# The maxima row of an attention step is made two key tiles earlier

## The diff under test

The first eight of a step's 64 maxima (MAX_LEAD) are made in tiles 14 and 15 of the step two before it, the other 56 in tiles 0 to 13 of the step just before it, and the transpose comes in tile 14. VectorE does the first of the eight between the reduction to `max_q` and the split of the row, and the other seven behind the split. Bank 7 serves the transpose and the third bank of the ring. TensorE's loop over the steps of a group is unrolled, and its waits for query and key loads stand at the start of each step, for the step two ahead.

```diff
--- before.py
+++ after.py
@@ -64,6 +64,7 @@
 SEARCH_BITS, SEARCH_ROUNDS = 5, 6
 V_RING = 5
 MAX_RING = 3
+MAX_LEAD = 8
 
 
 def build(nc, x, emb, norm_w, w_in, conv_w, conv_b, x_proj, dt_w, dt_b, a_log, d_skip, w_out, ffn, consts, out):
@@ -1001,12 +1002,19 @@
                     dve.scalar_tensor_tensor(qk_left[:, ck(c)], bn(item % 8, CH), scale, qk_part[t][:, 0, ck(c)],
                                              ALU.mult, ALU.subtract).then_inc(f_qk_left, 1)
 
-            def max_dve(step):
-                for m in range(HG * 4 * 4):
+            def max_part_dve(step, ms):
+                for m in ms:
                     dve.wait_ge(f_mscore, step * (HG * 4 * 4) + (m + 1))
                     dve.tensor_reduce(max_part[:, m // 4, m % 4:m % 4 + 1], bank[:, 5 + m % MAX_RING, :], AX_X, ALU.max).then_inc(f_mred, 1)
+
+            def max_dve(step, later):
+
+                max_part_dve(step, range(MAX_LEAD, HG * 4 * 4))
                 dve.wait_ge(f_mred, (step + 1) * (HG * 4 * 4))
                 dve.tensor_reduce(max_q[:], max_part[:], AX_X, ALU.max).then_inc(f_mx, 1)
+                if later:
+                    dve.wait_ge(f_mx, step + 1)
+                    max_part_dve(step + 1, range(1))
                 dve.wait_ge(f_mxt, step + 1)
                 dve.wait_ge(f_qrow, step * 48)
                 turned = bank[0:HG * 4, 7, 0:P]
@@ -1017,20 +1025,24 @@
                 dve.tensor_copy(max_row[:, 1, :], max_left).then_inc(f_max_part, 1)
                 dve.wait_ge(f_max_part, step * 3 + 4)
                 dve.tensor_tensor(max_row[:, 2, :], max_left, max_row[:, 1, :], ALU.subtract).then_inc(f_mxrow, 1)
+                if later:
+                    max_part_dve(step + 1, range(1, MAX_LEAD))
 
             def take_o(step, g, c):
                 dve.wait_ge(f_pv, (step + 1) * KT + PV0)
                 dve.tensor_scalar(xa[:, g, bass.ds(c * CK, CK)], bank[:, 4, :], 1.0, None, ALU.mult).then_inc(f_attn, 1)
-            max_dve(0)
+            max_part_dve(0, range(MAX_LEAD))
+            max_dve(0, True)
             for t in range(4):
                 dve.wait_ge(f_qk_store[t], 16 * len(PAIRS))
             for g in range(NG):
-                with dve.Fori(0, NC - 1) as c:
-                    max_dve(c + (g * NC + 1))
+                whole = NC if g < NG - 1 else NC - 2
+                with dve.Fori(0, whole) as c:
+                    max_dve(c + (g * NC + 1), True)
                     take_o(c + g * NC, g, c)
-                if g < NG - 1:
-                    max_dve((g + 1) * NC)
-                take_o(g * NC + NC - 1, g, NC - 1)
+            max_dve(NG * NC - 1, False)
+            take_o(NG * NC - 2, NG - 1, NC - 2)
+            take_o(NG * NC - 1, NG - 1, NC - 1)
 
             for g in range(NG):
                 dve.wait_ge(f_sums, g + 1)
@@ -1378,14 +1390,15 @@
                                     start=kt == 0, stop=kt == KT - 1, tile_position=(0, 32 * h), skip_group_check=True)
                 ins.then_inc(f_pv, 1)
 
-            def attn_pe(step, g, c, ahead):
+            def attn_pe(step, g, c, ahead, later):
 
                 for kt in range(KT):
 
-                    ms = list(range(4 * kt + 4, 4 * kt + 8)) if kt < KT - 1 else []
+                    if kt < KT - 2:
+                        of, ms = (step + 1, ahead), range(MAX_LEAD + 4 * kt, MAX_LEAD + 4 * kt + 4)
+                    else:
+                        of, ms = (step + 2, later), range(4 * (kt - KT + 2), 4 * (kt - KT + 2) + 4)
                     if kt == 0:
-                        if ahead:
-                            max_pe(step + 1, *ahead, range(4))
                         pe.wait_ge(f_qrow, (step + 1) * 48)
                     for half in range(2):
                         pe.wait_ge(f_p, step * (2 * KT) + (2 * kt + half - 1 + P0))
@@ -1393,14 +1406,14 @@
                             ins = pe.matmul(bank[:, h, :], k_stack[g % 2][0:KR + 3, h, kt * P:(kt + 1) * P],
                                             q_stack[0:KR + 3, q_cols(c, h, CK)], start=True, stop=True)
                         ins.then_inc(f_st, 1)
-                        if ahead:
-                            max_pe(step + 1, *ahead, ms[half:half + 1])
-                    if ahead and kt == KT - 1:
-                        max_end(step + 1)
+                        if ahead and kt == KT - 2 and half == 1:
+                            max_end(step + 1)
+                        if of[1]:
+                            max_pe(of[0], *of[1], ms[half:half + 1])
                     if kt:
                         values(step, g, kt - 1)
-                    if ahead:
-                        max_pe(step + 1, *ahead, ms[2:])
+                    if of[1]:
+                        max_pe(of[0], *of[1], ms[2:])
                 values(step, g, KT - 1)
             pe.wait_ge(f_k_pad, 2)
             pe.wait_ge(f_kload[0], 16)
@@ -1409,21 +1422,25 @@
                 max_pe(0, 0, 0, range(8 * b, 8 * b + 8))
                 value_rows(KT // 2 + b)
             pe.wait_ge(f_v_sb, KT)
+            pe.wait_ge(f_qfirst[1], 16)
+            max_pe(1, 0, 1, range(1))
             max_end(0)
-            for g in range(NG):
-                for c in range(1, NC):
-                    if g:
-                        pe.wait_ge(f_qload[c], 16 * g)
-                    else:
-                        pe.wait_ge(f_qfirst[c], 16)
-                with pe.Fori(0, NC - 1) as c:
-                    attn_pe(c + g * NC, g, c, (g, c + 1))
-                if g < NG - 1:
-                    pe.wait_ge(f_kload[g + 1], 16)
-                    pe.wait_ge(f_qload[0], 16 * (g + 1))
-                    attn_pe(g * NC + NC - 1, g, NC - 1, (g + 1, 0))
+            max_pe(1, 0, 1, range(1, MAX_LEAD))
+            def q_ready(step):
+
+                if step >= NG * NC:
+                    return None
+                g, c = step // NC, step % NC
+                if g:
+                    if c == 0:
+                        pe.wait_ge(f_kload[g], 16)
+                    pe.wait_ge(f_qload[c], 16 * g)
                 else:
-                    attn_pe(g * NC + NC - 1, g, NC - 1, None)
+                    pe.wait_ge(f_qfirst[c], 16)
+                return g, c
+            for step in range(NG * NC):
+                ahead = ((step + 1) // NC, (step + 1) % NC) if step + 1 < NG * NC else None
+                attn_pe(step, step // NC, step % NC, ahead, q_ready(step + 2))
             def fc1(items):
 
                 for item in items:
```

## The program it belongs to

```
qkv = x_qkv.reshape(B, N, 3, NUM_HEADS, HEAD_DIM).transpose(2, 0, 3, 1, 4)
q, k, v = (qkv[0], qkv[1], qkv[2])
scale = HEAD_DIM ** (-0.5)
attn = jax.nn.softmax(jnp.einsum('bhqd,bhkd->bhqk', q, k) * scale, axis=-1)
x_attn = jnp.einsum('bhqk,bhkd->bhqd', attn, v)
```

## Where the time went without the edit

| what | before |
|---|---|
| time, median of 3 | 2825.25 us |
| profiled execution: its time, its span | 2819.77 us, 2818.0 us |
| first and last transpose of the maxima (L1369) | 2079.1 us, 2637.2 us |
| 2384 to 2435 us: busy PE, DVE, ACT | 47.88, 43.14, 32.55 us |
| 2130 to 2638 us: L1007 DVE, 640 reductions | 399.2 us busy, 75.9 us idle before |
| same stretch, PE L1393 waiting for DMA into spare from c_row (the row) | 16.5 us, 9 times, longest 4.2 us |
| same stretch, PE L1364 waiting for DMA into spare from qk_parts (queries) | 7.2 us, 2 times, longest 3.6 us |
| row parts, from issue to landing (L444), min, median, max | 1.6, 2.8, 8.7 us |

### Profiler output for the unedited kernel

The page is one execution under the profiler, slowest core; times in us unless marked ns, Lnnn a source line. Parts: engine busy times, 40 slices in busy tenths (PEclk is TensorE's granted clock), DMA queues, the critical chain, the costliest instruction groups (busy, mean ns, idle before and its releaser), DMA issues.

```text
span 2818.0 us, 42789 instructions
## 1 busy us (share of the span) xinstructions
PE 2476.5 (88%) x11674; PEld 1055.9 (37%) x11674; DVE 2249.5 (80%) x2620; ACT 2039.5 (72%) x3296; POOL 1543.5 (55%) x845
## 2 busy tenths in 40 slices
PE   5889989899988888998998898885599989999998
PEld 2344433444433444444444444433232222222233
DVE  3789977899965999999999999967288878888422
ACT  1799866899826999999999999942236655666720
POOL 2389871699813899999999999955200000000000
PEclk9799998899998999999999999995769999999999
DMA  3312100322103011211211101120420010000000
GB/s 55 74 39 62 48 23 9 88 60 55 32 1 82 30 34 37 57 37 37 56 34 37 37 32 36 37 57 0 123 79 11 6 29 12 6 7 0 1 0 23
DMA packets 64881, 104.53 MB, mean 37 GB/s; under 512 B 15852, under 2 KB 23023, under 8 KB 64688
## 3 DMA queue, kind: packets, MB, share of 16 engines
q1 hardware_dynamic: 62320, 95.47, 12.2%
q0 software_dynamic: 2464, 7.87, 1.3%
HBM read 77.20 MB, written 16.52 MB: 33 GB/s over the span
## 4 chain that ended last, share of the span: by engine, by line
PE 51%; ACT 17%; DVE 14%; issue 12%; DMA 3%; SPq 1%; DVEq 1%; ACTq 1%; POOL 0%; POOLq 0%
DVE region L924 10%; PE bank L1254 9%; ACT region L662 7%; PE bank L1364 6%; PE bank L1227 6%; ACT weights L686 5%; PE bank L1393 5%; PE bank L1377 5%; PE bank L1130 4%; PE bank L1237 3%; PE bank L1483 2%; PE bank L1434 1%; PE bank L1160 1%; DMA spare<-c_row 1%; PE bank L1339 1%
## 5 line engine op out<-in xcount | busy, mean ns | idle before, releaser
L500 POOL TENSOR_TENSOR region<-region,c_row 128x1024 f32<-128x1024 f32 x576 | 1248.6, 2194 | 91.2 <-DVE region L924 90.3
L924 DVE TENSOR_TENSOR_SCAN region<-weights,state,bank 128x512 f32<-128x512 f32 x864 | 1031.8, 1260 | 49.8 <-PE bank L1254 43.2
L662 ACT ACTIVATE region<-scratch,spare 128x384 f32<-128x384 f32 x1344 | 787.4, 600 | 22.9 <-PE bank L1254 22.5
L1254 PE MATMUL bank<-ident,region 128*128 128x128 f32 x4608 | 685.9, 285 | 105.6 <-ACT region L662 72.8
L1254 PEld LDWEIGHTS bank<-ident,region 128*128 128x128 f32 x4608 | 500.8, 142 | 620.7 <-DVE region L924 487.9
L1227 PE MATMUL bank<-region,fold 128*64 128x512 f32 x2304 | 627.4, 623 | 39.4 <-DVE region L885 19.5
L1007 DVE TENSOR_REDUCE max_part<-bank 128x1 f32<-128x512 f32 x768 | 478.1, 684 | 125.0 <-PE bank L1364 124.6
L747 ACT ACTIVATE scratch<-bank 128x1024 f32<-128x1024 f32 x384 | 372.6, 1021 | 226.6 <-PE bank L1393 226.3
L686 ACT ACTIVATE weights<-scratch,a 128x512 f32<-128x512 f32 x576 | 408.3, 709 | 26.1 <-DVE region L924 21.8
L686 ACT ACTIVATE weights<-spare,a 128x512 f32<-128x512 f32 x576 | 407.8, 708 | 10.5 <-DVE region L924 10.1
L924 DVE TENSOR_TENSOR_SCAN region<-weights,bank 128x512 f32<-128x512 f32 x288 | 328.2, 1202 | 30.3 <-PE bank L1254 23.2
(11 more groups left out here) (200 smaller groups left out, 1791.7 us busy)
## 6 DMA issues: line engine op xcount, KB each, us to landing
c_row<-c_rows SPq DMA_DIRECT2D x384, 128.0 KB, 2.8
spare<-region SPq DMA_DIRECT2D x12, 384.0 KB, 6.1
scratch<-region SPq DMA_DIRECT2D x12, 384.0 KB, 6.0
delta_rows<-region SPq DMA_DIRECT2D x6, 768.0 KB, 4.1
spare<-delta_rows SPq DMA_DIRECT2D x6, 768.0 KB, 8.3
scratch<-delta_rows SPq DMA_DIRECT2D x6, 768.0 KB, 8.6
qk_parts<-scratch SPq DMA_DIRECT2D x12, 384.0 KB
qk_parts<-region SPq DMA_DIRECT2D x12, 384.0 KB
```

The lines of the kernel that those rows point to most:

```text
L500: pool.tensor_tensor(group[:, :, 0:CK], group[:, :, 1:CK + 1], c_row[:, i, :].unsqueeze(1).broadcast_to([P, 2, CK]), ALU.mult).then_inc(s_ ...
L662: act.activation(bu_t[:, i, b, :, m, :], dtu_t[:, 4 * c + b], ACT.Copy, scale=b_t[:, bass.ds(s * 2 + ((4 * c + b) * n + 2 * i + m), 1)]).t ...
L924: dve.tensor_tensor_scan(h_slot[:, NJ * i + j, half, 1:CK + 1], a_slot[:, (UNITS * i + u_) % A_SLOTS, :], bn(BU_BANK + (UNITS * i + u_) % ...
L1254: ins = pe.transpose(bank[:, BU_BANK + (UNITS * i + u_) % BU_BANKS, b * P:(b + 1) * P], bu_t[:, i, b, u_].rearrange("p n d -> p (n d)"), i ...
```

## Expected

The prediction took TensorE to set the pace inside a step, with waiting at the seams on top. Ten ordinary seams (26 us) and group 1's (some 9 us) sum to 35 us less: 2790 us, range 2777 to 2808.

## On the chip

Change in run time: -1.7%.

With the change the kernel takes 2776.93 us (2773.4 to 2779.55, 4 runs); the kernel before, over 4 runs, 2827.59 us. The ratio is 0.9826 with a 95% interval of 0.9805 to 0.9846, so 49 us less (44 to 55). The profiled execution took 2775.66 us with a span of 2773.9 us.

The account below looks back on a forecast made before the run.

Parts of the forecast that it names:

- TensorE sets the pace inside a step, 2.84 us a key tile: In the attention, twelve key tiles pass in 34.04 us, so a step of 16 tiles is worth 45.4 us.
- The row's landing is what costs, and two tiles of lead hide it: At the seam, the row's 1.2 us on VectorE and 4.0 us transfer run beside 5.7 us of TensorE work.
- What stays at a seam: 2.0 us: After the change, waiting for reductions, the transpose and refilling the exponentials' pipeline take 2.0 us in place of 4.65.
- The wait of the first moved maximum for all reductions: At the seam, the first moved maximum waits until all 64 reductions are done, about 1.2 us.
- The filling of the exponentials: At the seam, refilling the exponentials' pipeline still takes about 0.5 us after the change.
- An ordinary seam gives 2.65 us, ten of them 26 us: In the attention, each ordinary seam falls from 4.65 to 2.0 us; ten such seams give 26 us.
- the 4.65 us of a seam: Time over 45.4 us in the first four steps on average: TensorE waits for last reductions, turned maxima and row parts.
- At the seam of group 1, 9 us more: Where group 1 begins, the row leaves before the 1.6 MB key load and a query wait goes: some 9 us.
- 12.0 us of seam: Time over 45.4 us in the 57.4 us step in which group 1 begins, before the change.
- TensorE's wait of 3.6 us for the last chunk of queries: At the seam of group 1, TensorE would no longer wait 3.6 us for queries, part of the some 9 us there.
- The sum, 35 us: Whole gain in the attention: 26 us from ten ordinary seams and some 9 us from that of group 1.
- The strongest way to the other side: At each seam VectorE falls behind, stalling TensorE 5 us or more, the row late: about 2835 us; chance of slower 0.03.

## Review

### Why the prediction was right in direction and mechanism, and too small

The prediction was 2790 us, 35 us less than before; measured were 2776.93 us and 49 us less (44 to 55), at the lower edge of the range given (2777 to 2808 us), a hair beyond it. A step is one round of 16 key tiles, and a seam is the passage from one step to the next. The main cause of the gain is that the row of maxima, made two tiles earlier, lands before TensorE wants it, so that nothing at the seam waits for it: an ordinary step takes 47.01 us in place of 50.06 on average. Point by point:

**TensorE sets the pace inside a step, 2.84 us a key tile.** Right, and unchanged: the tiles take 2.84 us after the change too, so 45.4 of a step's 47.00 us are the tiles.

**The row's landing is what costs, and two tiles of lead hide it.** Right, and the main cause. With the change complete but the row's copy held back to about where it left before, the kernel took 2829.79 us against 2825.44 for the kernel before: the whole gain hangs on when the row leaves. With one tile of lead it took 2826.81 us, also no gain. With two it leaves 4.4 us ahead of the next step's first scores, which then do not wait.

**What stays at a seam: 2.0 us.** Measured 1.6 us (47.00 less 45.4). The wait of the first moved maximum for all reductions was put at 1.2 us; it is 0.73 us. The transpose is 0.27 us, as said. A wait that was not named, of the third moved maximum for the split of the row that is read from the same bank, is 0.22 us. The filling of the exponentials was put at 0.5 us; what is left for it is about 0.4.

**An ordinary seam gives 2.65 us, ten of them 26 us.** Mis-sized: over the ten the average went from 50.06 to 47.14 us (47.01 for eight of them, 48.83 for the first, 46.50 for the last), so 2.9 us, 29 us in all. The prediction took the 4.65 us of a seam as waiting alone, for reductions, transpose and row, and gave no size to each. Two parts were missed as causes, though they were in the 4.65. One is TensorE's clock: the gap made it fall to 1.2 GHz behind most seams. Where queries are loaded a step with such a stretch took 50.4 to 50.7 us against 48.9 to 49.3 us at full clock (52.0 us where group 2 begins); where none are, 49.7 against 48.4 us. Filling the gap with useless matmuls in the kernel before gave 14 us (2811.35 us), 6.8 us of it in the trace of the attention. The other is the load of queries, which leaves at the same moment as the late row and delays it at eight of the seams, not only where keys are loaded: a part of the row took 2.5 to 3.8 us to land at the seven seams with queries alone, and 1.6 us at the first two without a load.

**At the seam of group 1, 9 us more.** 57.44 became 47.01, 10.4 us. The prediction's own terms, 12.0 us of seam less the 2.0 that stay, give 10, and not the 9 that it added. The reason given was half right. The loads do hold the row up: with the loop unrolled and their start moved four tiles into the step, that step took 48.08 us with the row as late as ever. But TensorE's wait of 3.6 us for the last chunk of queries was no cost of its own: with the loop unrolled and that wait gone, and nothing else, the step still took 57.51 us.

**The sum, 35 us.** The trace shows 40.4 us for the attention stage, 5 more than the sum: 3 from the ordinary seams, 1.4 from that of group 1, 0.7 from outside the eleven steps. What lies between 40.4 and the measured 49 is scatter between executions as far as the traces show: unchanged stages happened to be 3.7 us shorter, and the profiled execution before (2819.77 us) lay 7.8 us below its median, the one after 1.3 us below. Part of that may be TensorE's clock, which the prediction did not count: over 27 executions of the kernel before the time ran from 2814.28 us at a mean granted clock of 0.941 to 2832.9 us at 0.935. In which stage they differed is not recorded.

**The strongest way to the other side, VectorE falling behind so that the ring of banks stalls TensorE by 5 us or more at each seam.** It did not come: VectorE is busy 41.65 of 47.00 us, and what TensorE waits for VectorE at the seam is 0.73 and 0.22 us.

The measured gain can be laid out by ratios to the kernel before. The unrolled loop alone is 0.9980, 6 us. With the loads moved away from the late row as well it is 0.9922, 16 us more. The full change is 0.9826, another 27 us (the last two parts give or take some 9 each, as the intervals of two runs come together, which were compared with different runs of the kernel before). In the traces the attention stage went from 600.5 us over 599.7 and 579.4 to 560.1 us, so the three parts are 0.8, 20.3 and 19.3 us. The last is 1.0 to 1.5 us for each of the eight steps at full clock, and 1.5, 2.4 and 4.6 us for the three steps with a stretch of low clock. The change as made does not move the loads; it gets the row away before they start, which does the same for the row.

### What to carry to other kernels

A small transfer that is made at the end of one stage and needed at the beginning of the next can cost more than its own flight, as it did here: it met the bulk loads that the same moment released, and the gap made TensorE's clock fall. So make it early enough to leave before those loads, or hold the loads back a few tiles; the latter was one line here and gave 20 us over the unrolled kernel in the traces, 16 us by the ratios. A lead that is a little too short may give nothing: one tile gave 0, two gave 49 us. When the cost of a gap is read from a trace, look at the granted clock behind it too, as the busy time of the following stretch can hold part of the price.

### What the runs showed of the hardware

- 120 added matmuls whose results nobody reads made the kernel 14 us faster (2825.44 to 2811.35 us). The granted clock was 1.00 in eight of its eleven steps, against three before.
- TensorE's clock fell to 1.2 GHz behind an idle time of 2.59 us and did not behind one of 1.57 us in the same run, with one tile of lead. But the length of the wait does not settle it alone: with the query loads moved away it fell behind waits of 0.79 and 0.59 us, and in the kernel before it stayed up behind 0.79 and 1.47 us.
- A copy of 16 x 128 bf16, one part of the row, took 1.6 us from issue to landing in the changed kernel (median of 36, at most 2.0 us); in the kernel before, the median was 2.8 us and the worst, at the seam with the load of keys, 8.7 us.
